# Masked graph attention: the mask transposes behind the odd product of a pair instead of the even one

## The edit

The four transposes are issued behind the odd product of each pair (`k` = 1 and 3) and no longer behind the even one (`k` = 0 and 2). Which block is transposed (`n + 1`, `kc`), the waits in `transpose_mask` and the work of all other engines stay as they are.

```diff
                     products(V, c + kc, n * PI + k, k, first and k == 0, last and k == PI - 1)
-                    if k % 2 == 0 and not (V.tail and last):
+                    if k % 2 == 1 and not (V.tail and last):
                         transpose_mask(n + 1, kc, True)
```

## The computation

```python
def gnn(h, adj, a):                       # h: 8192 x 256, adj: 8192 x 8192 of 0 and 1
    h1 = h @ a[:256]
    h2 = h @ a[256:]
    e = leaky_relu(h1 + h2.T, negative_slope=0.01)
    attention = softmax(where(adj > 0, e, -9e15), axis=1)
    return attention @ h

h = maximum(layernorm(x), 0.0)
x = x + gnn(h, adj, L0_gnn_a)
```

## The kernel as it stood

| | |
|---|---|
| time, median of 3 runs | 1670.42 us (1668.41 to 1678.08) |
| profiled execution: its own time, span | 1670.58 us, 1668.8 us |
| TensorE matmul (PE) busy | 1604.5 us, 96% |
| TensorE weight load (PEld) busy | 1594.2 us, 96% |
| VectorE (DVE) busy | 1439.5 us, 86% |
| ScalarE (ACT) busy | 1184.9 us, 71% |
| GpSimd (POOL) busy | 359.2 us, 22% |
| mean granted TensorE clock | 0.994 |
| the chain that ended last, TensorE's share | 76% |

### Profiler output for the unedited kernel

The page is one execution under the profiler, slowest core; times in us unless marked ns, Lnnn a source line. Parts: engine busy times, 40 slices in busy tenths (PEclk is TensorE's granted clock), DMA queues, the critical chain, the costliest instruction groups (busy, mean ns, idle before and its releaser), DMA issues.

```text
span 1668.8 us, 39111 instructions
## 1 busy us (share of the span) xinstructions
PE 1604.5 (96%) x13350; PEld 1594.2 (96%) x13350; DVE 1439.5 (86%) x2008; ACT 1184.9 (71%) x1240; POOL 359.2 (22%) x367
## 2 busy tenths in 40 slices
PE   4899999999999999999999999999999999999998
PEld 4798999999999999999999999999999999999998
DVE  6699999999999988888888888888888888888887
ACT  6677877777877767667667667667767767767764
POOL 4244223333434301003102102102201201201201
PEclk9999999999999999999999999999999999999999
DMA  4565677787777777656655656656656656656652
GB/s 158 168 223 173 214 229 232 222 247 235 221 251 230 227 226 222 198 170 198 200 176 181 214 175 190 201 173 203 192 181 192 204 171 190 211 164 195 209 171 88
DMA packets 170227, 330.39 MB, mean 198 GB/s; under 512 B 8624, under 2 KB 26032, under 8 KB 170160
## 3 DMA queue, kind: packets, MB, share of 16 engines
q1 hardware_dynamic: 145104, 288.38, 57.1%
q10 hardware_dynamic: 25056, 41.13, 7.4%
HBM read 308.38 MB, written 21.10 MB: 197 GB/s over the span
## 4 chain that ended last, share of the span: by engine, by line
PE 76%; ACT 6%; issue 5%; POOL 4%; DVE 3%; ACTq 1%; DVEq 0%; POOLq 0%
PE acc L807 24%; PE acc L810 23%; PE acc L809 23%; PE T L769 6%; ACT mask L452 2%; POOL xb L362 2%; ACT w_hi L461 2%; POOL xb L360 1%; ACT hb L516 1%; DVE W L649 1%; DVE w_lo L659 1%; ACT stage L515 1%; POOL h_hi L344 0%; ACTq L521 0%; ACTq L506 0%
## 5 line engine op out<-in xcount | busy, mean ns | idle before, releaser
L807 PE MATMUL acc<-h_hi,w_hi 128*128 128x258 f32 (+1 forms) x4096 | 1185.2, 289 | 5.9 <-DVE w_lo L659 4.7
L810 PE MATMUL acc<-h_hi,w_lo 128*128 128x258 f32 (+1 forms) x4096 | 1156.9, 282 | 0.0
L809 PE MATMUL acc<-h_lo,w_hi 128*128 128x256 f32 (+1 forms) x4096 | 1151.8, 281 | 0.0
L461 ACT ACTIVATE w_hi<-W 128x1024 fp32r<-128x1024 f32 x512 | 537.4, 1057 | 351.3 <-DVE W L649 305.5
L807 PEld LDWEIGHTS acc<-h_hi,w_hi 128*128 128x128 f32 x4096 | 774.8, 189 | 9.8 <-issue 5.6
L809 PEld LDWEIGHTS acc<-h_lo,w_hi 128*128 128x128 f32 x4096 | 779.8, 190 | 0.1
L649 DVE SCALAR_TENSOR_TENSOR W<-r_rep,g_all,T 128x512 f32<-128x512 f32 (+1 forms) x1024 | 718.3, 743 | 70.9 <-DVE w_lo L659 45.7
L810 PEld LDWEIGHTS acc<-h_hi,w_lo 128*128 128x128 f32 x4096 | 775.6, 189 | 0.0
L659 DVE SCALAR_TENSOR_TENSOR w_lo<-W,w_hi 128x1024 fp32r<-128x1024 f32 x512 | 657.5, 1284 | 136.4 <-ACT w_hi L461 65.0
L452 ACT ACTIVATE mask<-adj_in,mhalf 128x2048 fp8e5<-128x2048 int32 x256 | 509.6, 1990 | 29.7 <-POOL xb L362 10.9
L360 POOL TENSOR_TENSOR xb<-xb,stage 128x256 f32<-128x256 f32 x60 | 45.5, 758 | 797.1 <-ACT hb L516 797.1
(11 more groups left out here) (61 smaller groups left out, 229.6 us busy)
## 6 DMA issues: line engine op xcount, KB each, us to landing
adj_in<-in_adj_dram SPq DMA_DIRECT2D x256, 1024.0 KB, 5.4
part_sums<-stage ACTq DMA_DIRECT2D x24, 516.0 KB, 5.5
xo<-part_sums ACTq DMA_DIRECT2D x24, 516.0 KB, 3.6
r_rep<-r_rows SPq DMA_DIRECT2D x39, 256.0 KB, 3.5
xb<-in_x_dram ACTq DMA_DIRECT2D x15, 512.0 KB, 3.9
out_dram<-xb ACTq DMA_DIRECT2D x15, 512.0 KB, 3.1
xb<-in_x_dram SPq DMA_DIRECT2D x14, 512.0 KB, 6.7
xo<-in_x_dram SPq DMA_DIRECT2D x2, 512.0 KB, 6.7
```

What stands on the lines that cost most here:

```text
L461: nc.scalar.activation(w_hi[:, k % HL, :], W[:, k % 2, :], ACT.Relu).then_inc(s_hi, 1)
L807: nc.tensor.matmul(acc[:, t, 0:WC], w_hi[:, k % HL, cols], rhs_hi, start=start and u == 0, stop=False)
L809: nc.tensor.matmul(acc[:, t, 0:D], w_hi[:, k % HL, cols], rhs_lo, start=False, stop=False)
L810: last = nc.tensor.matmul(acc[:, t, 0:WC], w_lo[:, k % LL, cols], rhs_hi, start=False, stop=stop and u == 1)
```

## On the chip

The edit cost 4.6% of the run time.

The kernel takes 1749.68 us (median of 4 runs, 1747.02 to 1750.48) against 1672.07 us before (median of 4 as well); the ratio is 1.0458, interval 1.0424 to 1.0492. It is slower by about 78 us; the two profiled executions, spans of 1748.7 and 1668.8 us, stand 79.9 us apart. Every engine runs as many instructions as before; only their times have moved. TensorE's granted clock is the same but for 0.2% (mean 0.992, before 0.994), so it is not the clock.

What follows compares the result with a forecast made beforehand. The prediction took TensorE to bound the steps where the change acts. Its terms, 1670 + 50 + 25 - 18, gave about 1727 us; it predicted 1725 us, range 1690 to 1762.

Steps and rivals of the forecast that it cites:

- The loop and the slowdown: Transposes, weights, subtraction and hand-overs take 3.3 to 3.4 us, while TensorE is free after 3.15 us; slower, chance 0.91.
- 0.2 us in each of 256 pairs: TensorE stands about 0.2 us in each of the 256 pairs of products, adding 50 us in all.
- Score sums in front of the weights, 25 us: VectorE's score sums between subtraction and weights, hidden before, lose their reserve and come onto the path, adding an estimated 25 us.
- 18 us back from the transposes' own waits: TensorE's transposes mostly stop waiting for late masks and late weights (11.6 + 10.7 us), giving back say 18 us.

## Looking back

### Why the direction and the loop were right and the size fell short

The kernel became slower by 78 us, 1749.68 instead of 1672.07 us, where 55 us had been predicted. The main cause is a closed chain that became longer than the work TensorE has beside it: 3.4 us against 3.14 us in the loops of the full visits. (A pair is the time from one set of transposes to the next, two products. The kernel works in quarter visits of two steps and in full visits of eight, whose six middle steps run as a hardware loop; a step has two pairs.) Transposes one product later mean weights later, as VectorE may only begin them when the mask lies in PSUM; the subtraction stands behind the weights, and the second product from there needs it. Moving the transposes six of a product's 24 matmuls (0.72 us) forward again took the kernel from 1749.68 to 1687.47 us, so 62 of the 78 us hang on that chain's last fraction of a microsecond. With the transposes left behind the odd product and VectorE's subtraction put ahead of the weights, the kernel still took 1730.75 us, as pairs elsewhere became longer, but the pairs in the hardware loops, where the chain was cut, went from 6.54 us back to 6.16 us.

**The loop and the slowdown: right.** The prediction had TensorE free 3.15 us after the end of the odd product and the chain done after 3.3 to 3.4 us. In the loops of the full visits it was 3.4 us: 0.44 us of transposes, weights 0.17 us later, subtraction 1.32 us after these began, 1.22 us for it, 0.25 us more to the weight load. The mask was late as predicted, though VectorE waited 1.25 us for it there and not 1.8 us.

**0.2 us in each of 256 pairs: near in sum by luck, wrong in spread.** The 96 pairs in the hardware loops lost 0.38 us each, 36 us; a plain pair elsewhere lost 0.11 us. With GpSimd's additions cut short (next paragraph) the kernel after the change was still 59 us longer than the kernel before in the profiled executions: 36 us in the loops, 10 us in the last 19 of the first 24 quarter visits, 4 us in the first five, and 9 us around the full visits. So 59 us stand where 50 had been put, while plain pairs lost 0.38 or 0.11 us and not 0.2. The difference between the two kinds of plain pair is a register instruction for the address that carries the wait in a hardware loop: it adds 0.14 us to VectorE's start behind the transposes and 0.14 us to TensorE's behind the subtraction. With these loops written out the pairs fell from 6.55 to 6.27 us. While TensorE ran without a pause the instruction cost nothing: before the change both kinds took 6.16 us. The prediction also left out that TensorE loses 0.10 us more at a restart, as the second matmul follows 0.22 us after the first and not 0.12 us.

**Score sums in front of the weights, 25 us: the size about right by luck, the cause wrong.** From the sixth visit on the score sums cost nothing. They fell into VectorE's new wait: the 16 pairs that hold most of them took 6.25 to 6.28 us each, as plain pairs do. What came onto the path is GpSimd. The timeline of the kernel after, GpSimd's addition and VectorE's operations beside it:

```profile
310.56 1.41 DVE L649 SCALAR_TENSOR_TENSOR W<-r_rep,g_all,T 128x512 f32<-128x512 f32 x2 [1.07 <-PE T L769]
...
310.69 2.42 POOL L352 TENSOR_TENSOR stage<-stage,xo 128x1032 f32<-128x1032 f32 x1 [13.01 <-ACT stage L480]
...
311.88 2.31 DVE L659 SCALAR_TENSOR_TENSOR w_lo<-W,w_hi 128x1024 fp32r<-128x1024 f32 x1
...
316.76 0.42 DVE L638 SCALAR_TENSOR_TENSOR xo<-hb,a_ps 128x256 f32<-128x256 f32 x1
...
317.91 0.75 DVE L649 SCALAR_TENSOR_TENSOR W<-r_rep,g_all,T 128x512 f32<-128x512 f32 x1 [0.39 <-PE T L769]
```

The subtraction takes 2.31 us instead of 1.22 and ends at 314.19, 1.08 us after the addition: it did nearly all of its work behind it. That pair took 7.35 us. With the additions cut to 16 of 258 columns the kernel after the change took 1727.76 us, 22 us less, and the kernel before it, cut in the same way, 1671.20 against 1670.60 us. The cost came with the change, and two things had kept it away. The first is the order. In the timeline of the kernel before:

```profile
303.81 1.22 DVE L659 SCALAR_TENSOR_TENSOR w_lo<-W,w_hi 128x1024 fp32r<-128x1024 f32 x1 [0.57 <-PE acc L810]
304.19 3.12 POOL L352 TENSOR_TENSOR stage<-stage,xo 128x1032 f32<-128x1032 f32 x1 [13.80 <-ACT stage L480]
...
307.09 1.31 DVE L659 SCALAR_TENSOR_TENSOR w_lo<-W,w_hi 128x1024 fp32r<-128x1024 f32 x1 [0.54 <-ACT w_hi L461]
...
1202.15 1.23 DVE L659 SCALAR_TENSOR_TENSOR w_lo<-W,w_hi 128x1024 fp32r<-128x1024 f32 x1 [0.43 <-PE acc L810]
```

All 24 additions came while a subtraction was under way, and the next subtraction met only the end of the addition: it took 1.30 to 1.55 us, where after the change it takes 1.58 to 3.00 us. The second is the reserve: in the steady loop a subtraction ended at 1203.38 (last line) and its product began at 1205.17, 1.8 us later. How much each is worth was not separated.

The Trainium skill, in the page "SBUF — State Buffer", section "SBUF: two separate sides", says that a VectorE operation with two inputs in SBUF and a GpSimd operation that reads SBUF take their shared ports as a lock for the whole instruction, and whoever starts first keeps them. The trace agrees: the subtraction reads `W` and `w_hi` from SBUF and ends 1.08 us behind the addition, and so it does, to 0.01 us, at all 24 additions of both kernels; the weights, which take one input from PSUM, keep their 1.41 us beside it.

**18 us back from the transposes' own waits: wrong, and the step that cost the size.** The waits did go. The waits of TensorE from 310 to 1720 us, kernel after:

```profile
PE acc L807 <- DVE w_lo L659: 32.2, 37, 1.4
PE acc L807 <- ACT stage L480: 7.5, 13, 1.2
PE acc L807 <- ACT w_hi L461: 0.8, 4, 0.2
PE acc L807 <- issue: 0.4, 2, 0.3
```

No transpose waits any more, where 22.3 us had been. But the late mask and the late weights were only the first to be met of one delay: at a change of visit ScalarE stands for GpSimd and rounds `w_hi` late as well, so the subtraction is late and now the products wait instead. In the timeline of the kernel after:

```profile
931.14 0.51 ACT L515 ACTIVATE stage<-stage,rinv 128x256 f32<-128x256 f32 x1 [2.60 <-POOL xb L362]
...
933.13 1.52 DVE L659 SCALAR_TENSOR_TENSOR w_lo<-W,w_hi 128x1024 fp32r<-128x1024 f32 x1 [0.49 <-ACT w_hi L461]
...
934.80 0.36 PE L807 MATMUL acc<-h_hi,w_hi 128*128 128x258 f32 x1 [0.72 <-DVE w_lo L659]
...
939.52 0.38 PE L807 MATMUL acc<-h_hi,w_hi 128*128 128x258 f32 x1 [1.18 <-ACT stage L480]
```

The changes of visit came out no shorter: seven pairs around one of them took 46.9 us before, two of them 7.84 and 8.16 us, and take 49.3 us after, four of them 7.1, 7.3, 7.6 and 8.1 us. A wait that disappears in front of one instruction is a gain only if the next instruction does not depend on the same late thing.

Without that relief the prediction's own terms give 1670 + 50 + 25 = 1745 us. Measured in the profiled executions, 79.9 us apart, the loops make 36 us, GpSimd's additions 20 us (22 us by the medians), and everything else 23 us: the plain pairs with 0.11 us each, the first five visits and the changes of visit. This last part was not divided further.

### What to carry to other kernels

An engine that runs without a pause hides the slack that keeps it so. A late input is not yet a loss: here transposes put 2.24 us later, with a mask that was only 1.1 us early, cost the pairs in the loops nothing. Close the loop of waits and compare it with the work beside it; beyond that threshold the loss comes at once (0.38 us in each such pair when they were put 2.96 us later), and with it small delays that cost nothing before: address instructions under a wait, contention between engines, restarts. Count a vanished wait as a gain only after asking what the next instruction waits for.

### What was not expected

- Between VectorE's subtraction and GpSimd's addition, whoever comes first decides who pays. Before the change, GpSimd's addition took 3148 ns in the mean, each time behind a subtraction that was under way; after it 2513 ns, and VectorE's subtractions rose from 1284 to 1311 ns in the mean of all. The addition, off the path, became faster at the cost of the subtraction, which is on it.
- In a hardware loop, the register instruction for an address that carries the wait costs 0.14 us per hand-over, on VectorE (0.77 against 0.63 us from transposes to weights) and on TensorE (1.47 against 1.33 us from the start of the subtraction to the weight load). It costs a pair 0.28 us (6.55 against 6.27 us) once the wait is on the path, and nothing before.
- Writing this loop out took 26 us away and brought 16 us back: the pairs at the five jumps back of the outer loop, whose body had become longer, took 9.2 to 12.0 us, and TensorE stood there for nothing that the profile names (3.13 us in one case).
